# A dense matrix for 512 instead of 256 nodes in a graph convolution, summed in four parts a group, with expert weights loaded whole

## The chip, the cores and the metric

One core of a Trainium2 chip. The metric is the device time of one execution in microseconds; it was 1132.07 us before the change, the median of three runs (1131.81 to 1133.78).

## What is computed

A graph of 3125 nodes with 256 features each and 50,000 weighted edges, sorted by destination. Destinations are drawn as 3125 u², so low nodes receive far more edges than high ones.

```python
x = x + gnn(layernorm(x));  x = x + ffn(layernorm(x))
# gnn: ew = clip(|edge_weight|), deg = segment_sum(ew, dst) + 1, dis = rsqrt(deg); two layers of
xw = h @ W                                   # 256 x 256
agg = segment_sum(dis[src]*ew*dis[dst] * xw[src], dst) + dis²*xw + b
h = relu(layernorm(agg, g, be)) + h
# ffn: eight experts, softmax gates, all of them on every node
y = relu(bn(relu(bn(h @ W1[e] + b1[e])) @ W2[e] + b2[e])) @ Wo[e] + bo[e];  out = sum_e gate[e]*y
```

## The kernel before, in words

The nodes are 25 tiles of 128. The edges are 56 groups of 7 chunks, 128 edges to a chunk. A preparation computes the layer norm, the degrees from transposed edge lists, and `table[0]` = dis · (x W) in DRAM.

**Edge pass.** Groups are taken from the last to the first (`OG` of them, loop variable `i`, chunk `c`). For each chunk POOL gathers 128 source rows from the table into a ring of 14 places (`gathers`, L619, an indirect DMA; it may run 13 chunks ahead of PE), DVE builds a weighted one-hot of the destinations (`onehots`, L1438), and PE multiplies the two into `psE` (`edge`, L958). After seven chunks DVE adds `psE` to two adjacent tiles of `agg` (`take`, L1492). As edges are sorted, a block of tiles at the high end is complete after a known number of groups; `B1` lists the blocks of the first layer in order and `K1` the groups that each waits for. A finished block gets bias, clean-up and statistics (`conv` L1524, `clean_conv` L1531, `block_stats` L1501), a root on ACT and `block_rstd`, norm on ACT (L718), gain, relu and residual (L1542 to L1550), is transposed on PE (L1014), evicted by ACT (L739), multiplied by the second layer's W (`second_table`, L1024), evicted to `t2st` (L749) and stored as rows of `table[1]`; `own_rows` (L1568) copies them to `agg` as the start of the second layer's sums. The second pass can gather only when all of `table[1]` is stored.

**Dense matrix.** The first `FIRST` = 15 groups go to nodes below 256 only (`DT` = 2 tiles) and are not gathered. Their edges instead build a matrix A of weights, source by destination: `dense_A[128, 25, 256]`, used for both layers. For each of the 119 chunks of 17 groups ACT makes a wide one-hot of 25 · `SLAB[g]` columns in two passes (`wide_onehots`, L731 Abs and L733 Relu; 7 buffers), DVE a one-hot of the source within its tile (`dense_onehots`, L1446; 8 buffers), and PE multiplies them in float32 into `psH` or `psY` (`dense`, L980), up to 1000 columns and two banks to a chunk; after a group DVE adds the slab at a column offset from a register to A (`dense_take`, L1460). These chunks are spread over the first 27 groups of the edge loop. `apply_first` (L985) multiplies A by a copy of the table, 2 x 25 matmuls, in groups 28 to 32; `apply_second` (L985) by the new table rows, in groups 35 to 39 for the tiles of the first four blocks, the rest after the loop in two lots; `dense_add` (L1468) adds the product to `agg`.

**Experts.** `W1`, `W2`, `Wo` are each eight matrices, split in a high and a low half of 32 bits (`split_piece` L707 on ACT, `low_weights` L1555 on DVE, two experts to a piece). Twelve pieces come one after the other through two staging buffers (SP, `stage_piece` L460), each waiting until the piece two before is split. Blocks `B2` of the nodes then go through the experts (`hidden`, L1073 into `psH`; products into `psY`; L800, L803 on ACT; L1655, L1719 on DVE). The second edge pass is woven in between, chunk counts by `reach(k, e)`; the last of them fall in block 4 of 0 to 6.

Every engine's instruction order is written out by hand; waits are on semaphores, and a queue stops at the first wait that is not met. SP issues all plain DMAs in its order.

## Time and profile before

| what | value |
|---|---|
| median of the runs | 1132.07 us |
| the profiled execution's own time | 1133.44 us |
| its span, first to last instruction | 1131.3 us |
| mean granted TensorE clock | 0.946 |
| busy: PE, PE's weight loads, DVE, ACT, POOL | 985.9, 805.9, 779.0, 612.1, 610.6 us |
| matmuls | 5203 |
| gathers | 574, 1007 ns each on average |
| chain that ended last, by engine | PE 55%, DVE 20%, ACT 7%, POOL 6%, issue 6%, DMA 5% |

PE is TensorE's matmuls, DVE VectorE, ACT ScalarE, POOL GpSimd, SP SyncE. A float32 matmul leaves two records. A row of a timeline is its start, its length, engine, line, operation, written tile <- read tiles, shapes, count, and in brackets the idle time before it with what ended it. A row of the chain has start, length and what ran. Times in windows are from the span's start.

### The profile page before, as it was taken

What the parts mean: (1) busy time and instruction counts of PE and PEld (TensorE: products, weight loads), DVE (VectorE), ACT (ScalarE), POOL (GpSimd) and SP (SyncE); (2) the same over time, 40 slices, a digit from 0 to 9 for tenths busy, and PEclk for the clock granted to TensorE, in tenths of its full rate; (3) what the DMA queues carried; (4) which work ended last, traced back from release to release, by engine and by line L of the source; (5) the groups of instructions that cost most, each with busy time, mean ns of one, the idle gap of its engine ahead of it and who ended that gap; (6) DMA issues with size and microseconds to landing.
All of it is one profiled execution on the core that took longest, in us unless ns stands there. A gap on an engine that the chain in (4) does not pass through costs nothing.

```text
span 1131.3 us, 15890 instructions
## 1 busy us (share of the span) xinstructions
PE 985.9 (87%) x5203; PEld 805.9 (71%) x5203; DVE 779.0 (69%) x2032; ACT 612.1 (54%) x947; POOL 610.6 (54%) x651
## 2 busy tenths in 40 slices
PE   2942778999999898839789999999999999999898
PEld 1841546576656675628678888888888888887797
DVE  6885675857465757465676886878678687866654
ACT  3735566879997112013545545465554545566564
POOL 7304777777775777646725766567466656200000
PEclk9965899999999987978899999999999999999999
DMA  6209545444434545342313324223322422110000
GB/s 180 95 7 319 165 123 179 140 121 140 122 106 122 176 136 177 111 133 85 103 47 103 99 79 146 61 82 91 114 85 83 141 66 82 41 47 1 19 1 14
DMA packets 69455, 117.16 MB, mean 104 GB/s; under 512 B 11455, under 2 KB 50838, under 8 KB 69374
## 3 DMA queue, kind: packets, MB, share of 16 engines
q0 software_dynamic: 27552, 75.27, 23.0%
q1 hardware_dynamic: 41822, 40.87, 11.4%
q8 instruction: 44, 0.72, 0.3%
q14 instruction: 37, 0.30, 0.1%
HBM read 99.79 MB, written 16.31 MB: 103 GB/s over the span
## 4 chain that ended last, share of the span: by engine, by line
PE 55%; DVE 20%; ACT 7%; POOL 6%; issue 6%; DMA 5%; DVEq 0%; SPq 0%; ACTq 0%; POOLq 0%
PE psH L1073 18%; PE psE L958 13%; PE psY L1073 8%; POOL ring L619 6%; DMA ring<-table,srcs 4%; PE psH L980 4%; PE psY L980 4%; DVE onehot L1438 3%; ACT hid L800 3%; PE psY L985 2%; DVE hid_lo L1655 2%; DVE acc L1719 2%; PE psN L1024 2%; ACT hid_hi L803 1%; DVE stats L1501 1%
## 5 line engine op out<-in xcount | busy, mean ns | idle before, releaser
L619 POOL DMA_INDIRECT ring<-table,srcs x574 | 578.3, 1007 | 328.7 <-issue 171.8
L958 PE MATMUL psE<-ring,onehot 128*128 128x256 f32 x1148 | 302.4, 396 | 65.9 <-DMA ring<-table,srcs 57.8
L958 PEld LDWEIGHTS psE<-ring,onehot 128*128 128x128 f32 x1148 | 214.7, 196 | 134.7 <-issue 91.5
L800 ACT ACTIVATE hid<-psH,hid_b,hid_s 128x512 f32<-128x512 f32 (+2 forms) x224 | 162.8, 727 | 190.1 <-PE psH L1073 169.9
L1655 DVE TENSOR_TENSOR hid_lo<-hid,hid_hi 128x512 fp32r<-128x512 f32 (+2 forms) x224 | 140.1, 633 | 148.9 <-ACT hid_hi L803 148.6
L1438 DVE TENSOR_SCALAR onehot<-iota,dm,ew 128x128 f32<-128x128 f32 x574 | 158.9, 359 | 0.3 <-DVE agg L1406 0.3
L803 ACT ACTIVATE hid_hi<-hid 128x512 fp32r<-128x512 f32 (+2 forms) x224 | 131.3, 586 | 7.3
L1073 PE MATMUL psY<-w_hi,hid_hi 128*128 128x256 f32 x400 | 120.5, 301 | 13.5 <-DVE hid_lo L1655 13.5
L1492 DVE SCALAR_TENSOR_TENSOR agg<-psE,mask_lo,agg 128x256 f32 x82 | 39.4, 481 | 132.2 <-PE psE L958 130.1
L1073 PE MATMUL psY<-w_hi,hid_lo 128*128 128x256 f32 x400 | 113.9, 285 | 0.0
L1073 PE MATMUL psY<-w_lo,hid_hi 128*128 128x256 f32 x400 | 113.8, 284 | 0.0
L733 ACT ACTIVATE mid<-mid 128x1000 f32<-128x1000 f32 (+15 forms) x119 | 104.2, 875 | 4.1
L731 ACT ACTIVATE mid<-mid 128x1000 f32<-128x1000 f32 (+15 forms) x119 | 91.8, 771 | 22.6 <-PE psH L980 15.5
L1073 PE MATMUL psH<-hnT_hi,w_hi 128*128 128x512 f32 (+2 forms) x224 | 87.5, 391 | 5.3 <-ACT hid L800 5.3
L1073 PEld LDWEIGHTS psY<-w_hi,hid_hi 128*128 128x128 f32 x400 | 77.0, 192 | 19.4 <-DVE hid_lo L1655 18.3
L1073 PE MATMUL psH<-hid_hi,w_hi 128*128 128x512 f32 (+2 forms) x224 | 85.2, 380 | 5.0 <-DVE hid_lo L1655 5.0
L1719 DVE SCALAR_TENSOR_TENSOR acc<-psY,gate,acc 128x256 f32<-128x256 f32 x200 | 83.4, 476 | 5.9 <-PE psY L1073 4.5
L1073 PE MATMUL psH<-hnT_hi,w_lo 128*128 128x512 f32 (+2 forms) x224 | 85.1, 380 | 0.0
L1073 PE MATMUL psH<-hnT_lo,w_hi 128*128 128x512 f32 (+2 forms) x224 | 84.8, 379 | 0.0
L1073 PE MATMUL psH<-hid_hi,w_lo 128*128 128x512 f32 (+2 forms) x224 | 82.9, 370 | 0.0
L1073 PE MATMUL psH<-hid_lo,w_hi 128*128 128x512 f32 (+2 forms) x224 | 82.5, 368 | 0.0
L1073 PEld LDWEIGHTS psY<-w_lo,hid_hi 128*128 128x128 f32 x400 | 77.2, 193 | 0.7
(253 smaller groups left out, 1447.2 us busy)
## 6 DMA issues: line engine op xcount, KB each, us to landing
ring<-table,srcs POOLq DMA_INDIRECT x574, 2.8
acc<-in_L_ffn_W SPq DMA_DIRECT2D x16, 256.0 KB, 3.8
hn<-in_x SPq DMA_DIRECT2D x6, 512.0 KB, 7.8
normed<-hn SPq DMA_DIRECT2D x6, 512.0 KB, 3.2
table<-agg SPq DMA_DIRECT2D x6, 512.0 KB, 5.3
h_res<-resid SPq DMA_DIRECT2D x5, 512.0 KB, 5.0
h_res<-normed SPq DMA_DIRECT2D x4, 512.0 KB, 5.6
mid<-table SPq DMA_DIRECT2D x1, 2048.0 KB, 13.1
```

The source lines that it names most:

```text
L619: p.indirect_dma_start(ring[:, m % RING, :], None, table[layer], bass.IndirectOffsetOnAxis(ap=srcs[:, col:col + 1], axis=0)).then_inc(s_ga ...
L731: a.activation(oh, iota_d[:, 0:w], ACT.Abs, bias=nkey[:, q:q + 1]).then_inc(s_dense_abs, 1)
L733: a.activation(oh, oh, ACT.Relu, bias=ewd[:, q:q + 1], scale=newd[:, q:q + 1]).then_inc(s_dense_d, 1)
L800: a.activation(hid[:, m, 0:w], psH[:, m, 0:w], ACT.Relu, bias=hid_b[:, l, col:col + 1], scale=hid_s[:, l, col:col + 1]).then_inc(s_hid_fre ...
L803: a.activation(hid_hi[l][:, m, 0:w], hid[:, m, 0:w], ACT.Copy).then_inc(s_hid_hi, 1)
L958: q.matmul(psE[:, m % 2, 0:D], onehot[:, mc % RING, :], ring[:, mc % RING, :], start=c == 0, stop=c == C - 1).then_inc(s_used, 1)
L980: last = q.matmul(ps[:, first:end], one_hot_s[n % NS], one_hot_d[n % ND][:, first:end], start=c == 0, stop=c == C - 1)
L1073: last = q.matmul(ps, lhsT, rhs, start=start and i == 0, stop=stop and i == 2)
L1438: v.tensor_scalar(onehot[:, m % RING, :], iota[:, :], dm[:, col:col + 1], ew[:, col:col + 1], ALU.is_equal, ALU.mult).then_inc(s_oh, 1)
L1492: last = v.scalar_tensor_tensor(part, psE[:, m % 2, 0:D], mask[:, g:g + 1], part, ALU.mult, ALU.add)
L1655: v.tensor_tensor(hid_lo[l][:, m, 0:w], hid[:, m, 0:w], hid_hi[l][:, m, 0:w].bitcast(F32), ALU.subtract).then_inc(s_hid_lo, 1)
L1719: last = v.scalar_tensor_tensor(acc[par][:, t, :], psY[:, u, (t % 2) * D:(t % 2 + 1) * D], gate[par][:, t, e:e + 1], acc[par][:, t, :], AL ...
```

## The change

The dense matrix covers 512 nodes (`DT` = 4). It needs [128, 25, 512] and so lies over `hn` and the buffers after it that the preparation and later the experts use. FIRST becomes 21, so 35 groups are gathered in each layer (245 chunks instead of 287); the dense chunks become 168 (24 groups). A group is summed in four parts (chunks 0-1, 2-3, 4-5, 6), each with its own base column and width (3 to 20, so at most 500 columns and one bank), and each taken by DVE on its own. The dense chunks are spread over groups 0 to 21. `apply_first` is done tile by tile in groups 12-14, 16-18, 20-22 and 23-25 into `psH`; `apply_second` in groups 28 to 34 for 19 tiles, then five tiles and one. `B1` and `K1` are new, and DVE's and ACT's steps for a block that ends in the dense stretch are spread over chunks. The second edge pass is given out a little faster (`steps`). Weights are loaded eight matrices at a time into the memory of their low halves and split in place; the last four pieces are split after the loop.

```diff
-DT = 2
+DT = 4
+PARTS = [(0, 2), (2, 2), (4, 2), (6, 1)]
+NPART = len(PARTS)
+def width(first, n):
...
+    return min(512 // NT, ceil(N * (p * p - max(q, 0.0) ** 2)) + 2)
...
-NS = 8
-DENSE_STEPS = 27
-APPLY_FROM, APPLY_STEPS = 28, 5
-B1 = [(21, 4), (17, 4), (13, 4), (9, 4), (6, 3), (0, 2), (4, 2), (3, 1), (2, 1)]
-SLOT1 = [0, 0, 0, 0, 0, 0, 2, 0, 1]
+NS = 12
+B1 = [(21, 4), (17, 4), (13, 4), (0, 2), (9, 4), (2, 2), (7, 2), (5, 2), (4, 1)]
+SLOT1 = [0, 0, 0, 0, 0, 0, 2, 0, 2]
+K1 = [5, 10, 16, 20, 24, 28, 30, 33, OG]
+DENSE_STEPS = 22
+APPLY = {0: range(12, 15), 1: range(16, 19), 2: range(20, 23), 3: range(23, 26)}
+EARLY_BLOCKS, EARLY_FROM, EARLY_STEPS = 5, 28, 7
-LOW_AT = [1, 1, 6, 7, 28, 29, 30, 31, 34, 35, 36, 37]
+LOW_AT = [3, 4, 5, 6] + [CLOSED + n for n in range(2, 6)]
-    steps, step = 4 * NE - 2, NE * (k - 1) + e - 1
+    steps, step = 4 * NE - 6, NE * (k - 1) + e - 1
...
+    SPREAD = [k + 1 < DENSE_STEPS for k in K1]
@@ SP
+        def load_weights(t):
+            for e in range(NE):
+                sp.dma_start(raw[t][:, e, :, :], (W1, W2, Wo)[t][e]...).then_inc(s_raw_in[t][e // 2], 16)
-        stage_piece(0)
-        stage_piece(1)
+        load_weights(0)      (after the two copies of the table)
+            if i == DENSE_STEPS + 1:
+                sp.wait_ge(s_dense_used, DCH)
+                sp.wait_ge(s_dense_take, DG * NPART)
+                load_weights(1)
+            if i == CLOSED + 1:
+                sp.wait_ge(s_apply, len(DENSE_BLOCKS))
+                load_weights(2)
...
+        sp.wait_ge(s_dense_add, len(DENSE_BLOCKS) + 1)
+        load_x(0)
         sp.wait_ge(s_acc_clear, 1)
-        load_x(0)
@@ ACT
+        clear(0, half, half // 5)
...
+        act.wait_ge(s_cols, 4)
+        act.wait_ge(s_A_clear, 5)
+        clear(half, NT * DN, half // 5)
         act.sem_inc(s_early, 1)
...
             if t == 2:
-                act.wait_ge(s_apply, 1)
-            a.activation(w_hi[t][:, e:e + 2, :, :], stage[u], ACT.Copy)
+                act.wait_ge(s_apply, len(DENSE_BLOCKS) + 1)
+                act.wait_ge(s_own, NB1)
+                act.wait_ge(s_t2_out, 16 * NB1)
+            a.activation(w_hi[t][:, e:e + 2, :, :], raw[t][:, e:e + 2, :, :], ACT.Copy)
...
         norm(1, 0)
+        for piece in range(len(LOW_AT), PIECES):
+            split_piece(piece)
         root(NB1 + 2)
@@ PE
         def dense(n):
+            k = part_of(c)
+            p = g * NPART + k
-            if c == 0 and g >= 2:
-                pe.wait_ge(s_dense_take, g - 1)
+            if c == first and p >= 2:
+                pe.wait_ge(s_dense_take, p - 1)
-            ps = (psH_f, psY_f)[g % 2]
-            for first in range(0, w, 512):
...
+            q.matmul(psY[:, p % 2, 0:w], one_hot_s[n % NS], one_hot_d[n % ND][:, 0:w], start=c == first,
+                     stop=c == first + count - 1).then_inc(s_dense_used, 1)
...
             if EARLY_FROM <= i < EARLY_FROM + EARLY_STEPS:
                 if i == EARLY_FROM:
-                    pe.wait_ge(s_dense_add, 1)
-                    pe.wait_ge(s_own, 4)
-                    pe.wait_ge(s_take, i - 1)
+                    pe.wait_ge(s_dense_take, DG * NPART)
...
+                for m in range(at * n // EARLY_STEPS, (at + 1) * n // EARLY_STEPS):
+                    pe.wait_ge(s_own, 1 + [EARLY_TILES[m] in range(s, s + w) for s, w in B1].index(True))
+                    apply_second([EARLY_TILES[m]])
-        pe.wait_ge(s_own, 7)
+        pe.wait_ge(s_own, NB1 - 1)
         pe.wait_ge(s_take, OG)
         apply_second(LATE_TILES)
         transpose_h(NB1 - 1)
@@ DVE, preparation
-            pre(v.tensor_reduce(gext[:, 0:1], dstf, AX.X, ALU.min))
-            pre(v.tensor_reduce(gext[:, 1:2], inside, AX.X, ALU.max))
+            for i, (t, op) in enumerate(((dstf, ALU.min), (inside, ALU.max))):
+                o = i * NPART
+                pre(v.tensor_reduce(gext[:, o:o + 3], t[:, 0:6 * 128].rearrange("p (k n) -> p k n", k=3), AX.X, op))
+                pre(v.tensor_reduce(gext[:, o + 3:o + 4], t[:, 6 * 128:ROW], AX.X, op))
+                pre(v.tensor_reduce(gext[:, 2 * NPART + i:2 * NPART + i + 1], gext[:, o:o + NPART], AX.X, op))
...
+        for a in range(2):
+            pre(v.tensor_copy(parts[:, a, :, :], psY[:, 1, at:at + NPART * DG]...))
+        pre(v.tensor_tensor(r, gmin, low[:, :], ALU.max))
...
@@ DVE, edge loop
+            for c in range(C):
+                onehots(0, (i + 1) * C + c, (i + 1) * C + c + 1)
+                source_onehots(i + 1, c)
+                if i + c > 0:
+                    dense_takes(*next_to(i, c, -1))
+                    (SPREAD blocks: clean at chunk 1 of group K1, statistics at 3, rstd at 5,
+                     gain at chunk 1 of the next group, relu and residual at 4)
             take(0, i)
...
+                if i + 1 == K1[b] + 2 and not SPREAD[b]:
+                    gain_and_shift(0, b)
+                    relu_and_residual(0, b)
...
+        v.memset(acc[1][:, BT - 1, :], 0.0).then_inc(s_acc_clear, 1)
+        low_weights(8)
...
+                if k == 0 and e < 3:
+                    low_weights(9 + e)
```

## Rows read from the trace of the kernel before

**Rows 1.** The page: busy time with its share of the span, and instructions, by engine.
```profile
PE 985.9 (87%) x5203; PEld 805.9 (71%) x5203; DVE 779.0 (69%) x2032; ACT 612.1 (54%) x947; POOL 610.6 (54%) x651
```

**Rows 2.** By stretch: window, length, busy (count) of PE, PEld, DVE, ACT, POOL; clock, DMA.
```profile
294.00:360.00 66.00, 66.00 (x214) 39.70 (x213) 38.77 (x112) 60.58 (x59) 47.64 (x49) 1.00 0.41 122
...
590.00:991.00 401.00, 395.71 (x2173) 348.07 (x2172) 309.95 (x775) 210.66 (x317) 236.13 (x228) 0.99 0.31 91
```

**Rows 3.** All gathers: min/median/max length in ns, first and last start.
```profile
L619 POOL DMA_INDIRECT ring<-table,srcs x574: 940/946/2583, 98.4 to 974.3; - x192
```

**Rows 4.** POOL's timeline: one gather at 285 us, two gaps, the passage between layers.
```profile
285.38 0.94 POOL L619 DMA_INDIRECT ring<-table,srcs  x1 [0.30 <-issue]
...
353.69 0.94 POOL L619 DMA_INDIRECT ring<-table,srcs  x1 [2.03 <-PE psE L958]
...
363.90 0.94 POOL L619 DMA_INDIRECT ring<-table,srcs  x1 [5.48 <-PE psE L958]
...
475.84 0.95 POOL L619 DMA_INDIRECT ring<-table,srcs  x1 [0.30 <-PE psE L958]
493.23 1.04 POOL L619 DMA_INDIRECT ring<-table,srcs  x1 [16.44 <-DMA table<-t2st]
```

**Rows 5.** PE's timeline at 288 us and from 357 us.
```profile
288.78 1.03 PE L958 MATMUL psE<-ring,onehot 128*128 128x256 f32 x4
...
357.90 1.84 PE L980 MATMUL psH<-mid 128*128 128x512 f32 x4
359.58 3.62 PE L1024 MATMUL psN<-gW_sb,hT 128*128 128x256 f32 x16
```

**Rows 6.** The chain among the experts: e = 2 and e = 7 of blocks 4, 5.
```profile
928.76 2.87 PE psY L1073 x24
...
985.24 0.87 PE psN L1067 x8
986.11 2.87 PE psY L1073 x24
...
1018.70 2.86 PE psY L1073 x24
...
1065.05 3.14 PE psY L1073 x24
```

**Rows 7.** DVE from 95 to 500 us by shape: total us, mean ns of one.
```profile
L1460 DVE TENSOR_TENSOR hn<-hn,psH 128x350 f32 x1 | 0.5, 522 | 0.3 <-issue 0.3
...
L1555 DVE TENSOR_TENSOR w_lo<-acc,w_hi 128x1024 fp32r<-128x1024 f32 x12 | 14.5, 1216 | 0.0
```

**Rows 8.** DVE's timeline at 285 us.
```profile
285.04 1.89 DVE L1438 TENSOR_SCALAR onehot<-iota,dm,ew 128x128 f32<-128x128 f32 x7
286.84 0.86 DVE L1446 TENSOR_SCALAR mid<-iota,mid 128x128 f32<-128x128 f32 x4
```

**Rows 9.** ACT from 95 to 500 us by shape.
```profile
L733 ACT ACTIVATE mid<-mid 128x1000 f32<-128x1000 f32 x14 | 17.1, 1221 | 0.5
...
L733 ACT ACTIVATE mid<-mid 128x125 f32<-128x125 f32 x4 | 2.0, 492 | 0.1
```

**Rows 10.** The passage: timelines of DVE and PE from 479 to 503 us.
```profile
479.87 0.47 DVE L1492 SCALAR_TENSOR_TENSOR agg<-psE,mask_hi,agg 128x256 f32 x1
...
481.05 6.21 PE L985 MATMUL psY<-agg,hn 128*128 128x256 f32 x28
...
492.07 0.69 DVE L1468 TENSOR_TENSOR agg<-agg,psY 128x512 f32<-128x512 f32 x1 [2.09 <-PE psY L985]
...
502.81 0.69 DVE L1615 TENSOR_TENSOR acc<-acc,hc 128x512 f32<-128x512 f32 x1
```

**Rows 11.** Preparation: timelines of DVE and ACT.
```profile
69.23 0.22 DVE L1291 TENSOR_TENSOR gnum<-gnum,mask_hi 128x56 f32<-128x56 f32 x1
...
60.36 5.89 ACT L685 ACTIVATE hn<-hn 128x1280 f32<-128x1280 f32 x5
```

**Rows 12.** DMA issues: count, KB each, us to landing.
```profile
acc<-in_L_ffn_W SPq DMA_DIRECT2D x16, 256.0 KB, 3.8
```

More of the change, by code:

```diff
@@ L154, in limits, with lower_limits @@
     return lim
+def lower_limits():
+    return [float(T * sum(g >= n for n in TILE_GROUPS)) for g in range(G)]
 def runs(values):
@@ L1384, in _ @@
[L1384 to L1389 removed]
+        pre(v.tensor_copy(nkey[:, :, 0:C], by_group(dint)))
@@ L1665, in _ @@
         far_edges(1)
-        dense_add(2)
+        second = len(DENSE_BLOCKS) + 1
+        dense_add(second, psY_f, 0, sum(B2[0]))
+        dve.wait_ge(s_dense_add, second)
         conv(1, 0)
@@ L1669, in _ @@
         block_stats(B2[0][1], hc)
+        dense_add(second, psY_f, sum(B2[0]), DT)
         block_rstd(B2[0][1], s_stat, NB1 + 1)
```

424 lines of the change are left out of this document (243 added, 181 removed).

## The prediction

> **What bounds the kernel now.** Read first how busy each engine is: PE 87% of the span of 1131.3 us [rows 1]. Then by stretch: preparation to 98 us; the first edge pass to 480; a passage to 512; then the experts, with the second pass woven in until 991 us, where PE is busy for 395.7 of 401 us [rows 2]. So there an edge chunk costs its full PE time. In the first pass POOL sets the pace: 287 gathers between 98.4 and 475.84 us, each 0.95 us and 0.30 us of issue [rows 3, 4]. Without its two gaps at 353 and 363 us (2.03 and 5.48 us, 6.9 more than twice the usual 0.30) that is 1.29 us a gather. The gaps mark the one place where PE is the bound: the dense chunks are then 1000 columns wide, and from 294 to 360 us PE is busy without a break and ACT for 60.6 of 66 us [rows 2].
>
> **Prices on PE.** A record's length runs some 0.17 us over the next start, so I count from start to start: 1000 dense columns 1.68 us, and eight 256-wide float32 matmuls 3.45 us (3.62 less 0.17) [rows 5], 0.432 us each. An edge chunk and an apply matmul have that shape. Eight transposes take 0.87 us [rows 6]. These prices predict the old crowded stretch: groups 20 to 26 run from 288.78 to 359.58 us, 70.8 us. They hold 49 edge chunks (21.2 us), 31 dense chunks of 29,075 columns (48.8 us) and 0.9 us of transposes: 70.9 us. PE ran back to back; handshakes cost nothing.
>
> **First pass, after.** The loop has 35 groups instead of 41: 42 gathers fewer in each layer. Dense chunks go from 119 to 168, but narrower: 45,250 columns instead of 69,650, now in groups 0 to 21 at 7.64 a group. If gathers alone counted, the pass would lose 42 x 1.29 = 54 us. But the first apply doubles to 100 matmuls and moves from groups 28 to 32 into groups 12 to 25, on top of the widest chunks. PE in groups 12 to 21: 70 edge chunks 30.2 us; 29,150 columns 49.0 us; 67 apply matmuls 28.9 us; two blocks' transposes and tables 8.6 us; together 116.7 us, where POOL needs 70 x 1.29 = 90 us. POOL may run 13 chunks ahead and no more; the rest stalls it.
>
> DVE there: the take of a 350-wide part is 0.52 us [rows 7], 44 parts 23 us; edge and source one-hots at most 0.26 us each (7 in 1.80 us) [rows 8], 38 us; edge takes and two blocks' stages as before; some 90 us. It is level with PE only in groups 16 and 17, where block 2 adds its 12 us; for that I add 2 us. ACT: a pass is 0.39 us plus 0.83 us per 1000 columns [rows 9], so 76 pairs are at most 108 us, nearer 100 as its records overlap too, and 9 us of norms and evictions: just under PE. So groups 12 to 21 take 119 us.
>
> The clock of the pass: preparation grows by 3 us (below), so the first gather is at 101.4 and the 84th at 209.8; PE opens group 12 some 5 us later at 215 and ends group 21 at 334. POOL then stands 13 chunks ahead and needs 77 more: last gather at 433.3 us. From there to the end of the last take it was 4.5 us (475.84 to 480.34) [rows 4, 10]; PE's in-order waits for own rows and evictions in groups 28 to 34, where its work is 60 us against POOL's 63, another 2. The last take ends at 439.8 instead of 480.3: **-40.5 us**, of a possible 54.
>
> **Preparation.** DVE is the chain there. The change adds about 11 small instructions ahead of dis (reductions in parts and their joins, a multiply, two copies, a max with its conversions, a broadcast max), 0.2 to 0.3 us each by [rows 11]: 3 us; bounds 1 and 6. ACT clears a second half of the matrix, 5.9 us by the first [rows 11], ahead of its first wide one-hots. Cover: the first gather lands 7 us after issue, and groups 0 to 11 leave ACT spare. Without it, those 6 us.
>
> **Weights.** Eight loads of 256 KB go in a row, three times; one took 3.8 us [rows 12]. The first lot lies behind the table copies on SP, and ACT reads it in group 2; the others have two groups. SP's stores of h and table rows queue behind them and have a group of slack. Nothing, unless the copies are late: then ACT waits out of the seven one-hots that it is ahead.
>
> **Passage to the experts.** Count from the end of the last take (before: 480.34). Then block 7 was finished, and 14 late applies (481.05 to 487.09) just covered DVE's chain for the last tile [rows 10]. After, gain and relu of block 7 (two tiles, 4 x 0.72) come behind the last take, so PE, which waits for them, transposes at +2.9 and ends the table at +6.4. Behind it in PE's queue stand 12 matmuls of the last early share to +11.6, 20 late ones to +20.2, and only then the last tile's transposes, table and eviction (2.6 us, 487.09 to 489.7 before): +22.8. ACT's root for the last tile queues behind block 7's eviction, but its h is ready by +11.3, so PE ends last. Before, the same point was +9.35: **+13.4 us**, for the gathers and for dense_add alike. Bounds: 8 us if early shares fall before the wait, 16 if own rows come late.
>
> The second dense_add (0.69 us [rows 10]) and four weight splits on ACT (each at most its 1000-wide pass, 1.22 us [rows 9]) stand before the root, in ACT's 6 us between norm and root. Four low halves on DVE at 1.22 us [rows 7]: one under the logits, three in the first block, whose chain alternates between engines: +1.5 us (0 to 5). load_x(0) now follows dense_add; a load of its size took 3.8 us [rows 12], it is read 10.7 us after dense_add (492.07 to 502.81) [rows 10]: hidden; if not, 2 us.
>
> **Experts.** Of the 42 chunks, 11 fall in blocks 1 to 3 and one in block 4's start: 12 x 0.432 = 5.2 us. The other 30 leave e = 3 to 7 of block 4, where without edges PE meets gaps. From e = 2 to e = 7 block 4 took 57.35 us with 37 chunks, block 5 took 46.35 us with none [rows 6]; 7 chunks stay, so 11.0 - 3.0 = 8.0 us instead of 13. Together **-13.2 us** (10 to 18).
>
> **Sum.** 1131.3 - 40.5 + 13.4 + 1.5 - 13.2 = 1092.5 us of span; the profiled execution took 1133.44 us, 2.1 over its span and 1.4 above the median of 1132.07, so **1093 us**.
>
> One page speaks against this change. The row first: a gather at 285.38 us took 0.94 us while DVE ran seven one-hots [rows 4, 8]; the median of all is 0.946 [rows 3]. The Trainium skill's "SBUF — State Buffer", section "Who interferes with whom", says that tensor_scalar and copies from SBUF to SBUF can hold the port pair that GpSimd needs to write descriptors, so that gathers wait. By that rule, as an estimate, each of the 49 added source one-hots holds up one gather for its own length, and the sum comes out 13 us longer. The trace at 285 us does not agree.
>
> **The rivals.**
> The ring hides it (12%). If PE catches up within its 13 chunks, the last gather is at 101.4 + 244 x 1.29 = 416 us and the run 1076. For: the old stretch cost 6.9 us only. Against: PE's excess over POOL's pace is now 29 us and was 8.
> ACT or DVE becomes the bound (15%). If DVE's takes and ACT's waits for block statistics don't overlap PE, half of the 23 us of takes goes on top, 1105; with block stages in line 1120. For: ACT was 92% busy in the old stretch. Against: PE alone explained that stretch.
> Gathers slow down beside one-hots (6%): 49 more at 0.26 us [rows 8], each in the way of a gather, 13 us, 1106. For: single gathers take up to 2.58 us [rows 3]. Against: the one at 285 us.
> Slower than before (5%): psY's two banks. All 96 parts pass through them, and a take stands in DVE's queue behind one-hots. If every part stops PE for the take and two one-hots, 1.0 us, that is 96 us less 30 of spare in groups 0 to 11: 1159. It decides from 0.9 us for each of the 44 late parts. For: a sum was 7 chunks long and is 2. Against: PE has a part, 2.6 us, in hand.
> It doesn't run as meant (1%): a part spans more nodes than its width, and the flag sends everything to the general loops, 1400 rounds of 7 gathers a layer: over 20,000 us.
>
> **Numbers.** The forecast has 61%. The range, 1074 to 1112, takes in the ring rival, the milder form of the next and the bounds above. 0.2% is 2.3 us, about what a measurement of this kernel can tell. Faster: 61 + 12 + 15 + 6 = 94%. Of the 5 points of the two banks 1 is for a price at which they give back just the gain: no change 1%; slower 4 + 1 = 5%.
>
> **What would show it.** 490 gathers; gaps of POOL for PE between groups 13 and 22, 10 to 25 us in sum; PE busy without a break there for 119 us; the last first-pass gather near 433 us; some 26 us from the last take to the second pass's first gather (12.9 now, to 493.23 [rows 4, 10]), with PE's applies in them; the second half of block 4 8 us shorter. Wrong if POOL has no gaps there, if PE waits for takes, or if the median gather takes over 1.0 us.

## The result, and the profile after

The changed kernel takes **1114.99 us** (median of 4, 1112.27 to 1117.52) against 1132.71 us for the kernel before: a ratio of 0.984, 95% interval [0.982, 0.987], faster by 17.7 us. Measured a second time (e16 below) it took 1117.80 us, ratio 0.986 [0.984, 0.988]. The forecast was 39 us. The direction was right, the size less than half, and the time lies outside the range.

From the page of the changed kernel (busy time by engine, a group of instructions, DMA issues), and all its gathers (min/median/max length in ns, first and last start), beside [rows 1, 3, 12]:

```profile
PE 953.7 (85%) x5193; PEld 810.8 (73%) x5193; DVE 784.9 (70%) x2069; ACT 607.6 (54%) x1050; POOL 530.2 (48%) x567
...
L1049 PE MATMUL psY<-early_lo,early_hi 128*128 128x100 f32 (+17 forms) x336 | 111.5, 421 | 21.5 <-DVE dense_A L1563 21.5
...
early_lo<-in_L_ffn_W SPq DMA_DIRECT2D x16, 256.0 KB, 7.7
...
L665 POOL DMA_INDIRECT ring<-table,srcs x490: 940/946/2574, 103.0 to 914.1; - x164
```

84 gathers are gone and the median gather is what it was, 946 ns. What is new is in the second line: PE waits 21.5 us for DVE's takes of dense parts (L1563). The window view by stretch (columns as in [rows 2]) says where that happens:

```profile
150.00:224.00 74.00, 57.25 (x235) 45.71 (x234) 65.99 (x202) 62.85 (x126) 57.08 (x56) 0.91 0.42 125
220.92:351.13 130.21, 121.61 (x475) 89.89 (x475) 86.90 (x264) 97.20 (x163) 75.65 (x78) 0.97 0.36 107
```

The first row runs from PE's start of group 5 (150.46) to DVE's take of group 11 (223.1); PE itself opens group 12 at 220.92. DVE is busy for 66 of 74 us, ACT 63, PE only 57, and the granted clock is 0.91. The second is exactly groups 12 to 21, from PE's first edge matmul of group 12 to that of group 22: 130.2 us where 119 were forecast, and the granted clock is 0.97, not 1.

Milestones of the first pass. All are counted from the first gather of their run (which varies: 98.4 before, 103.0 in the profiled run of after, 99.8 to 103.0 in the others); a take is the start of DVE's first operation on the group, and "PE at 22" is the gather that the ring releases once PE has begun group 22:

```
                        take 11  take 16  take 18  take 21  PE at 22  last take | last take to: gather, dense_add
change (profiled)        120.2    176.6    205.7    244.3    249.4     354.0    |  27.5  27.3
change again (e16)       120.8    177.3    206.4    244.9    250.1     354.7    |  27.5  27.3
e1 four banks            121.2    178.6    207.2    245.7    250.9     355.8    |
e2 low halves later      118.4    175.5    206.4    244.9    250.1     356.0    |
e3 halved stages         126.5    186.8    211.6    251.2    254.8     359.6    |
e4 passage               121.4    177.9    205.6    244.1    249.3     353.1    |  21.3  21.7
e5 gain later            122.7    178.8    200.5    239.4    243.8     348.8    |  28.0  27.9
e6 less DVE work         118.1    175.6    203.2    241.7    246.9     353.2    |
e7 no apply              120.4    169.2    190.4    227.6    230.2     334.9    |
e8 together              119.2    175.5    198.4    237.3    241.7     347.8    |  23.0  23.3
e9 banks, less DVE       119.4    175.4    201.8    240.3    245.5     351.4    |
e10 half of ACT          120.7    177.2    207.2    245.7    250.9     355.6    |
e11 all three            116.9    172.7    199.9    238.4    243.6     349.7    |
e12 together, banks      118.5    174.6    196.4    235.3    239.7     345.4    |  22.7  23.1
e13 24 groups            118.9    174.2    193.9    233.5    236.6     353.1    |  26.6  26.4
e14 e12 on 24 groups     117.7    172.1    190.4    229.9    233.0     352.0    |  23.0  23.4
e15 finer waits          117.5    171.8    191.4    230.9    234.1     351.5    |  18.8  18.8
e17 e12, finer waits     118.0    174.1    197.3    236.2    240.6     347.8    |  19.3  18.8
```

Each row is one execution. How far to trust them is told by rows with the same instructions up to the last take: the change and e16 differ by 0.6 to 0.7 us up to the last take, e14 and e15 by 0.2 to 1.1, but e12 and e17 by 2.4 at the last take (345.4 and 347.8). So no difference of under some 2.5 us in this table is shown by itself. The profiled execution of e17 was moreover the slowest of its five, 1107.15 us against the median of 1100.00.

**How a stop looks.** PE's timeline at the longest one (start, length, operation, count; in brackets the idle time before it and what ended it):

```profile
286.64 0.60 PE L1029 MATMUL psE<-ring,onehot 128*128 128x256 f32 x2
291.23 0.98 PE L1049 MATMUL psY<-early_lo,early_hi 128*128 128x425 f32 x2 [4.00 <-DVE dense_A L1563]
292.05 0.65 PE L1029 MATMUL psE<-ring,onehot 128*128 128x256 f32 x2
292.49 1.62 PE L1049 MATMUL psY<-early_lo,early_hi 128*128 128x425 f32 x2
293.90 1.06 PE L1029 MATMUL psE<-ring,onehot 128*128 128x256 f32 x2
294.76 1.43 PE L1049 MATMUL psY<-early_lo,early_hi 128*128 128x425 f32 x2
296.03 0.60 PE L1029 MATMUL psE<-ring,onehot 128*128 128x256 f32 x2
296.46 0.88 PE L1049 MATMUL psY<-early_lo,early_hi 128*128 128x425 f32 x2
```

DVE and ACT at the same time in the same kernel:

```profile
284.31 0.57 DVE L1563 TENSOR_TENSOR dense_A<-dense_A,psY 128x400 f32 x1 [2.92 <-PE psY L1049]
287.63 1.23 DVE L1646 TENSOR_TENSOR hc<-hc,gvec 128x1024 f32<-128x1024 f32 x1 [2.75 <-ACT hc L781]
288.89 1.23 DVE L1647 TENSOR_TENSOR hc<-hc,gvec 128x1024 f32<-128x1024 f32 x1
...
290.61 0.56 DVE L1563 TENSOR_TENSOR dense_A<-dense_A,psY 128x400 f32 x1
```
```profile
284.21 0.65 ACT L795 ACTIVATE early_lo<-early_lo,early_hi 128x425 f32<-128x425 f32 x1 [3.13 <-PE psY L1049]
...
285.54 2.06 ACT L781 ACTIVATE hc<-hc,bnmr,brstd 128x256 f32<-128x256 f32 x4
```

Read it as one wait handed round three engines. ACT has its norm queued behind one-hots whose buffers PE must free, and waits 3.13 us for PE, which is in its apply matmuls. DVE has its gain queued ahead of a take, and waits 2.75 us for the norm. PE waits 4.00 us for the take. The window view of the three waits, in this order (columns as above):

```profile
281.08:284.21 3.13, 3.13 (x15) 2.55 (x14) 0.30 (x2) 0.00 (x0) 0.44 (x1) 1.00 0.03 5
284.88:287.63 2.75, 2.35 (x10) 1.42 (x8) 0.00 (x1) 2.74 (x6) 1.89 (x2) 1.00 0.34 95
287.24:291.23 3.99, 0.00 (x1) 0.00 (x1) 3.53 (x6) 3.89 (x7) 2.12 (x2) 1.00 0.23 68
```

In each of them at least one engine works: PE in the first, ACT and mostly PE in the second, DVE and ACT in the third. None of the three stretches has all engines idle. ACT's wait made the norm late, the late norm held up the gain, and the gain stood ahead of the take. After the stop PE runs at full pace for a moment and then at half: an edge chunk takes 0.86 us from start to start (293.90 to 294.76) instead of 0.43, a dense one 1.27 instead of 0.71. That is the lower of the two levels of the granted clock (1.2 against 2.4 GHz).

### The profile page after: what moved, and what is told of

Same layout as the page of the kernel before. It is cut to its first block, busy times and chain, and to the rows that moved or that the text cites. A ratio compares the mean times of both kernels' runs of the same rounds, so it can differ in the third digit from the quotient of the medians.

```text
span 1115.7 us, 16047 instructions
## 1 busy us (share of the span) xinstructions
PE 953.7 (85%) x5193; PEld 810.8 (73%) x5193; DVE 784.9 (70%) x2069; ACT 607.6 (54%) x1050; POOL 530.2 (48%) x567
## 4 chain that ended last, share of the span: by engine, by line
PE 54%; DVE 23%; ACT 10%; issue 6%; DMA 4%; POOL 3%; DVEq 1%; SPq 0%; ACTq 0%; POOLq 0%
PE psH L1145 17%; PE psE L1029 12%; PE psY L1145 8%; PE psY L1049 4%; ACT hid L869 4%; PE psH L1059 4%; PE psY L1069 3%; DMA ring<-table,srcs 3%; POOL ring L665 2%; DVE onehot L1533 2%; PE psN L1095 2%; DVE hid_lo L1778 2%; ACT hid_hi L872 2%; DVE acc L1849 2%; PE psN L1156 1%
## 5 line engine op out<-in xcount | busy, mean ns | idle before, releaser
L665 POOL DMA_INDIRECT ring<-table,srcs x490 | 496.0, 1012 | 348.0 <-PE psE L1029 160.9
L1029 PE MATMUL psE<-ring,onehot 128*128 128x256 f32 x980 | 261.1, 394 | 51.9 <-DMA ring<-table,srcs 49.4
L1029 PEld LDWEIGHTS psE<-ring,onehot 128*128 128x128 f32 x980 | 185.2, 196 | 99.7 <-issue 58.9
L1533 DVE TENSOR_SCALAR onehot<-iota,dm,ew 128x128 f32<-128x128 f32 x490 | 148.2, 355 | 1.5 <-issue 0.5
L1145 PE MATMUL psY<-w_hi,hid_hi 128*128 128x256 f32 x400 | 121.2, 303 | 20.0 <-DVE hid_lo L1778 20.0
L1049 PE MATMUL psY<-early_lo,early_hi 128*128 128x100 f32 (+17 forms) x336 | 111.5, 421 | 21.5 <-DVE dense_A L1563 21.5
L797 ACT ACTIVATE early_lo<-early_lo,early_hi 128x100 f32<-128x100 f32 (+17 forms) x168 | 102.8, 612 | 5.6
L795 ACT ACTIVATE early_lo<-early_lo,early_hi 128x100 f32<-128x100 f32 (+17 forms) x168 | 85.5, 509 | 34.1 <-PE psY L1049 33.4
L1049 PEld LDWEIGHTS psY<-early_lo,early_hi 128*128 128x128 f32 x336 | 66.4, 204 | 39.4 <-DVE dense_A L1563 29.0
```

Source lines behind the costliest of these rows:

```text
L665: p.indirect_dma_start(ring[:, m % RING, :], None, table[layer], bass.IndirectOffsetOnAxis(ap=srcs[:, col:col + 1], axis=0)).then_inc(s_ga ...
L795: a.activation(oh, iota_d[:, 0:w], ACT.Abs, bias=nkey[:, g, cc:cc + 1]).then_inc(s_dense_abs, 1)
L797: a.activation(oh, oh, ACT.Relu, bias=ewd[:, g, cc:cc + 1], scale=newd[:, g, cc:cc + 1]).then_inc(s_dense_d, 1)
L1029: q.matmul(psE[:, m % 2, 0:D], onehot[:, mc % RING, :], ring[:, mc % RING, :], start=c == 0, stop=c == C - 1).then_inc(s_used, 1)
L1049: q.matmul(psY[:, p % 2, 0:w], one_hot_s[n % NS], one_hot_d[n % ND][:, 0:w], start=c == first, stop=c == first + count - 1).then_inc(s_den ...
L1145: last = q.matmul(ps, lhsT, rhs, start=start and i == 0, stop=stop and i == 2)
```

## The experiments

The first theory (A) was that PE stands because a part sum has only two banks and its take queues behind long operations on DVE. Rival B: DVE simply has no time over in groups 5 to 11. Rival C: PE's own work in groups 12 to 21 decides, and what is lost before is made up.

**e1, four banks.** 

```diff
+FOUR = 12 * NPART
...
+def bank_of(p):
+    return p % 4 if p < FOUR else p % 2
...
-            if c == first and p >= 2:
-                pe.wait_ge(s_dense_take, p - 1)
+            if p == 2 and c == first:
+                pe.wait_ge(s_t1_raw, len(XP))
+            before = [m + 1 for m in range(p) if bank_of(m) == bank_of(p)]
+            if c == first and before:
+                pe.wait_ge(s_dense_take, before[-1])
...
-            q.matmul(psY[:, p % 2, 0:w], ...
+            q.matmul((psY, psH)[bank_of(p) // 2][:, bank_of(p) % 2, 0:w], ...
...
-                pe.wait_ge(s_dense_take, TILE_GROUPS[t] * NPART)
+                pe.wait_ge(s_dense_take, max(TILE_GROUPS[t] * NPART, FOUR))
...
```

DVE's take reads from the same four banks. From group 12 on there are two banks as before.

> The change with one thing altered: in groups 0 to 11 the part sums go through four PSUM banks (psY's two and psH's two, which nobody uses before group 12) instead of two. The changed kernel's median is 1114.99 us. Theory A (two banks and takes queued in DVE behind block stages stop PE, 14.7 us of it before group 12): PE's waits for dense takes before group 12 fall from 14.7 us to under 3, the take of group 11 moves from 223.1 to 211 to 215 us, and the run takes 1103 to 1108 us. Theory B (DVE has no time over in groups 5 to 11, it is busy for 66.0 of 74 us, so depth buys nothing): PE waits for source one-hots or late takes instead, the take of group 11 stays within 3 us, run 1112 to 1116. Theory C (PE's own work in groups 12 to 21 and the ring decide the end, what is lost earlier is made up): take of group 11 earlier, last take unchanged within 3 us, run 1112 to 1116.

Measured: 1118.87 us, ratio 0.987 [0.984, 0.991]. PE's waits in this kernel from 160 to 224 us (engine, line, what it waited for; us, times, longest):

```profile
PE psE L1034 <- DMA ring<-table,srcs: 7.3, 10, 1.8
PE psY L1057 <- DVE dense_A L1571: 6.2, 2, 5.5
```

The stops for takes fell, though not under the 3 us of A, and nothing came sooner: take 11 at 121.2 us, and the median lies above what any of the three expected. PE ran ahead, first to the gathers' pace, and then stood once for 5.5 us, because DVE was that far behind. A falls as an explanation of the time lost before group 12. For groups 12 to 21, where psH holds the first apply and the part sums keep two banks, e1 says nothing.

**e2, low halves later.** `LOW_AT = [3, 4, 5, 6] + ...` becomes `[22, 23, 24, 25] + ...`.

> The change with one thing altered: the first four low halves of the weights (DVE 1.22 us each, with their splits on ACT) move from groups 3 to 6 to groups 22 to 25, where DVE is busy for 36 of 56 us. Theory A (takes queued behind long operations): the waits behind them go, some 2 to 3 us, run 1111 to 1113. Theory B (DVE's total work in groups 5 to 11 decides): 4 x 1.22 = 4.9 us off the stretch to group 11, run 1109 to 1111. Theory C: no change, 1113 to 1117.

Measured: 1116.59 us, ratio 0.985 [0.982, 0.989]; the time that C expected. Take 11 came at 118.4, 1.8 us earlier, but groups 16 and 17 gave it back (take 16 to 18: 30.9 us against 29.1): over groups 12 to 21 (216.60 to 349.40 us) the granted clock is 0.95 here and 0.97 in the change.

**e3, stages in halves.**

```diff
-                    if SPREAD[b] and (i, c) == (K1[b], 1):
-                        clean_conv(n, o)
+                    if SPREAD[b] and i == K1[b] and c < 2:
+                        clean_conv(halves[c][1], halves[c][0])
...
-                    if SPREAD[b] and (i, c) == (K1[b] + 1, 1):
-                        gain_and_shift(0, b)
+                    if SPREAD[b] and i == K1[b] + 1 and c in (2, 3):
+                        gain_and_shift(0, b, halves[c - 2])
...
```

> The change with one thing altered: the LayerNorm stages of first-pass blocks that run beside dense chunks (clean, statistics, gain and shift, ReLU and residual) are issued in two halves of two tiles each, a half to a chunk slot, and gain and shift two slots later, so that ACT's norm is done; DVE's work is the same or a little more. Theory A (a take waits behind a whole stage of 2.4 us, and once behind ACT's norm): PE's waits for dense takes fall from 21.5 us to 8 to 14, run 1105 to 1110. Theory B (DVE's total work decides): 1114 to 1118, since each halved operation pays its fixed part twice. Theory C: no change.

Measured: 1119.67 us, ratio 0.989 [0.985, 0.992], 4.7 us slower than the change's first median and 1.9 than its second. Take 11 came 6 us later (126.5), in the direction of B: more operations on a full DVE. PE's waits for takes grew to 24.8 us instead of falling to 8 to 14. But take 16 to 18 fell to 24.8 us.

**e4, the passage.** In PE's queue of each group from 28 to 34 the early share moves ahead of the block's transposes and table; in group 34 that is block 7's. Then:

```diff
-        apply_second(LATE_TILES)
-        transpose_h(NB1 - 1)
-        second_table(NB1 - 1)
+        apply_second(LATE_TILES[:2])
+        transpose_h(NB1 - 1)
+        apply_second(LATE_TILES[2:4])
+        second_table(NB1 - 1)
+        apply_second(LATE_TILES[4:])
```

> The change with one thing altered, in the passage to the experts: in PE's queue the 12 applies of group 34's early share stand before block 7's transposes instead of after them, and the last tile's transposes and table are placed among the 20 late applies instead of behind them. My account of the passage (32 applies, 14.0 us, stand in PE's queue ahead of the last tile): from the last take to the second pass's first gather falls from 27.5 us to 17 to 20, to dense_add from 27.3 to 22 to 25, run 3 to 5 us less, 1110 to 1112. Rival (block 0 waits for the weights' splits and low halves, not for dense_add): the passage is shorter but the first FFN matmul or block 0's end does not move, run 1113 to 1116.

Measured: 1114.09 us, ratio 0.985 [0.981, 0.990], too wide to tell 5 us; the trace tells it. The chain of the changed kernel in the passage (start, length, what):

```profile
459.95 0.70 DVE hc L1654
...
460.70 1.13 PE psN L1085 x4
...
462.59 3.75 PE psN L1095 x8
466.35 13.97 PE psY L1069 x64
480.32 0.23 PE psH L1085 x2
...
485.12 0.70 DVE agg L1573
```

and of e4:

```profile
454.21 5.18 PE psY L1069 x24
459.39 0.45 PE psN L1085 x4
...
460.61 1.98 PE psN L1095 x8
...
465.19 3.72 PE psY L1069 x16
468.91 0.22 PE psH L1085 x2
469.13 3.46 PE psY L1069 x16
472.59 0.86 PE psH L1095 x4
473.45 3.47 PE psY L1069 x16
476.92 0.02 issue
476.94 0.70 DVE agg L1575
```

64 records are 32 matmuls: the 32 applies of the forecast, 13.97 us, stand ahead of the last tile. Filling the time in which PE waited for block 7 took 6.1 us off the way to the gathers and 5.5 off that to dense_add. Note the table: 3.75 us in the changed kernel, 1.98 in e4, the same eight records; the four transposes ahead of it 1.13 and 0.45. In the first PE had stood idle for 3.85 us before the transposes (456.85 to 460.70), in the second it came from 24 apply records without a break.

**e5, gain two slots later.** The part of e3 that helped, alone:

```diff
-                    if SPREAD[b] and (i, c) == (K1[b] + 1, 1):
+                    if SPREAD[b] and (i, c) == (K1[b] + 1, 3):
                         gain_and_shift(0, b)
-                    if SPREAD[b] and (i, c) == (K1[b] + 1, 4):
+                    if SPREAD[b] and (i, c) == (K1[b] + 1, 6):
                         relu_and_residual(0, b)
```

> The change with one thing altered: in first-pass blocks that run beside dense chunks, gain and shift comes two chunk slots later in DVE's queue and ReLU and residual two slots later, whole as before. In the changed kernel DVE waited 2.75 us for ACT's norm in group 17 with a take behind it, PE then stood for 4.00 us, and groups 16 to 18 took 29.1 us from take to take. In e3 the halved stages with this shift made that 24.8 us and lost 6 us in groups 10 to 12. Theory B2 (DVE full in groups 5 to 11; a closed loop of waits PE, take, norm, one-hot buffers in groups 16 and 17): take 16 to take 18 some 25 us, groups 10 to 12 as in the changed kernel (18.2 us), last take 3 to 5 us earlier. Rival (the halving brought the gain of e3, not the shift): no difference.

Measured: 1110.62 us in a single run. Take 16 to 18 took 21.7 us, 7.4 less; take 11 came 2.5 us later, PE at 22 5.6 us earlier and the last take 5.2. The same place on PE in e5, without the stop:

```profile
287.34 0.59 PE L1029 MATMUL psE<-ring,onehot 128*128 128x256 f32 x2
287.77 0.88 PE L1049 MATMUL psY<-early_lo,early_hi 128*128 128x425 f32 x2
288.49 0.59 PE L1029 MATMUL psE<-ring,onehot 128*128 128x256 f32 x2
288.92 0.88 PE L1049 MATMUL psY<-early_lo,early_hi 128*128 128x425 f32 x2
...
291.92 3.62 PE L1059 MATMUL psH<-early_lo,dense_A 128*128 128x256 f32 x16
```

So the order in DVE's queue made the stop: with the gain two slots later the wait no longer reaches PE. Group 17, from PE's first edge matmul of it to that of group 18, shrank from 17.7 to 11.8 us: 4.0 are the stop, and most of the other 1.9 the half clock behind it. The stops for takes did not go in sum (21.2 us in the first pass against 21.5); before group 12 they grew from 12.9 to 16.4 us, and PE opened that group only 1.6 us later, counted from the first gather. Groups 12 to 21 in e5:

```profile
222.52:345.46 122.94, 118.12 (x475) 88.01 (x475) 87.03 (x261) 96.27 (x162) 75.09 (x76) 1.00 0.38 109
```

Of the 7.3 us less, 3.8 are idle time of PE (4.8 us instead of 8.6) and the rest the clock, 1.00 instead of 0.97. Not all of the latter is the edit's: group 16 has a stop of 2.36 us for a take in both kernels, followed by half clock in the change (275.38 to 278.80 us, granted clock 0.50) and not in e5, nor in e4, which doesn't touch that stretch.

**e6, less work for DVE.** e2, and the two clean operations of these blocks left out.

> Leaves out the clean step (two operations, 1.24 us each for four tiles) of the first-pass blocks that run beside dense chunks, and has the low halves of the weights in groups 22 to 25 as e2. Between the take of group 4 and that of group 11 that is 2 x 2.5 + 3 to 4 x 1.22, some 9 us less for DVE. Theory B (DVE is full in groups 5 to 11 and sets PE's lateness there): first gather to take 11 falls from 120.1 us to 111 to 114, and the last take comes 6 to 9 us earlier than in the changed kernel, counted from the first gather. Rival (depth or PE's own work): under 3 us.

Measured: 1114.83 us in a single run; take 11 at 118.1, 2.1 us earlier, last take 0.8. The forecast of B (111 to 114) is missed: DVE's sum alone is not what holds groups 5 to 11.

**e7, the first apply left out.**

```diff
-            for j in range(first, end):
+            kept = [j for j in range(first, end) if t == 3 or j in (0, NT - 1)]
+            for j in kept:
                 last = q.matmul(psH_f[:, t * D:(t + 1) * D], dense_A[:, j, t * T:(t + 1) * T], t1_copy[j], ...
```

> Leaves out 69 of the 75 matmuls of the first apply for the first three tiles (62 of them in groups 12 to 21, 62 x 0.432 = 26.8 us of PE). Theory PE (in groups 12 to 21 PE's own work is the bound, and the ring has no slack): take 11 to take 21 falls from 124.1 us to 98 to 102, and the last take comes 22 to 27 us earlier. Rival (ACT or DVE would hold it next, ACT is busy for 95 of 123 us there): it falls by less than 15 us.

Measured: 1098.59 us in a single run. Take 11 to take 21 took 107.2 us instead of 124.1, and the last take came 19.1 us earlier. So PE's work is the largest single term there, but of 26.8 us taken away 10 came back by the takes, between what I expected of either theory. Counted at PE, groups 12 to 21 took 110.4 us (218.80 to 329.20) instead of 130.2, so 7 came back: PE stood for 12.5 us instead of 8.6 (3.98 us in group 17, as before, and a new stop of 3.35 us), and the granted clock was 0.94 instead of 0.97.

**e8, together.** e2, e4, e5, and ACT's norm placed right behind the statistics (at chunk 5 of group K1 instead of the group's end).

> The change with four things altered together: low halves later (e2), gain and shift later (e5) with ACT's norm right behind the statistics, and the passage of e4. If each is worth what the traces say (1.7 + 4 + 6 us): 1102 to 1106 us against 1114.99. If the gains don't add up, because the granted clock or the ring takes them back: 1108 to 1113.

Measured: 1109.67 us, ratio 0.979 [0.977, 0.982]: the gains don't add up in full. The norm's earlier place did not bring take 11 forward, 119.2 us against 118.4 in e2.

**e9, e10, e11: who else holds groups 5 to 11?** e9 is e1 and e6 at once. In e10 ACT's second pass in groups 0 to 11 is cut (`oh = oh[:, 0:8]` ahead of it) and, in the first expert block, the low halves stand at `e in (1, 3, 5)` instead of `e < 3`. e11 is e9 with the cut of e10.

> e1 and e6 at once: four banks before group 12, the clean step of the blocks beside dense chunks left out, low halves of the weights later. Alone, four banks brought PE's stops for takes from 14.7 to 6.2 us before group 12 without an earlier end, and 9 us less DVE work brought 2 us. Theory D (each stop is a burst of DVE stages that two banks can't bridge; DVE catches up only if it has time over): with both, the stops before group 12 go, and the take of group 11 comes 113 to 116 us after the first gather instead of 120.2; last take 5 to 8 us earlier, counted from the first gather. Rival E (ACT, without a gap from 196 to 222 us, holds PE next): take 11 stays at 117 to 120 us.

> Two edits in separate stretches. First: the second of ACT's two passes over a dense one-hot is cut to 8 columns in groups 0 to 11 (this leaves the weights of these one-hots out), some 0.3 us less for each of 84 chunks, 25 us of ACT. Theory E (ACT bound before group 12): take 11 comes 5 us or more earlier. Theory D: under 2 us. Second: in the first expert block the three low halves of the weights stand beside experts 1, 3 and 5 instead of 0, 1 and 2. If they cost block 0 its 3.1 us by lying in a row in DVE's chain, the block's 87.5 us become 85 to 86; if it is their work whatever its place, no change.

> e9 and the first edit of e10 at once: four banks, 9 us less DVE, 25 us less ACT before group 12. What is left then is the gathers' pace: the 84 gathers of these groups take 84 x 1.29 = 108.4 us and the last lands some 2.8 us after issue. Take 11 at 112 to 114 us after the first gather if D or E or both hold; if it stays at 117 or more, something that neither names holds it.

Measured, a single run each: 1113.58, 1119.65 and 1109.77 us; take 11 at 119.4, 120.7 and 116.9. ACT alone is nothing, and so falls E; D (113 to 116) falls too, and e11 lies far from the 112 to 114 of both, at the edge of "something that neither names". e9 has no stop of over 0.4 us for a take up to this one:

```profile
207.67 0.67 PE L1034 MATMUL psE<-ring,onehot 128*128 128x256 f32 x2
215.60 1.37 PE L1057 MATMUL psY<-early_lo,early_hi 128*128 128x300 f32 x2 [7.25 <-DVE dense_A L1571]
```

and DVE before it:

```profile
206.99 0.18 DVE L1256 RECIPROCAL brstd<-brstd 128x4 f32<-128x4 f32 x1 [1.36 <-ACT brstd L779]
...
212.10 1.23 DVE L1654 TENSOR_TENSOR hc<-hc,gvec 128x1024 f32<-128x1024 f32 x1 [0.91 <-ACT hc L786]
213.36 1.23 DVE L1655 TENSOR_TENSOR hc<-hc,gvec 128x1024 f32<-128x1024 f32 x1
...
215.08 0.46 DVE L1571 TENSOR_TENSOR dense_A<-dense_A,psY 128x300 f32 x1
```

Depth lets PE run to the end of what DVE has done and lose in one stop what it lost before in several. What DVE goes through there is a serial chain, with two round trips to ACT (root and norm), and both of them queue behind ACT's one-hots. With all three loads lightened take 11 comes 3.3 us earlier and PE at 22 comes 5.8 earlier. That this chain is what holds take 11 is a reading of the timelines: no run takes it away, and e8, which shortens one of its trips, gained nothing there. What the low halves do in block 0 is not their place: counted from the block's first psY matmul to that of the next, its 87.4 us became 88.4.

**e12, e8 with four banks.**

> e8 (low halves later, norm sooner and gain later, the passage reordered) with the four banks of e1 as well. Theory D: with two banks' worth more depth beside less DVE work, 2 to 4 us less than e8's 1109.67. Otherwise the same as e8 within 1.5 us.

Measured: 1107.28 us, ratio 0.977 [0.975, 0.979]; against e8's interval that decides nothing, and its last take, 2.4 us earlier than e8's, is no proof either: e17, with the same first pass as e12, has it at 347.8 us, as e8.

**e13, the same work over 24 groups.** 

```diff
-K1 = [5, 10, 16, 20, 24, 28, 30, 33, OG]
-DENSE_STEPS = 22
-APPLY = {0: range(12, 15), 1: range(16, 19), 2: range(20, 23), 3: range(23, 26)}
+K1 = [5, 10, 16, 21, 24, 28, 30, 33, OG]
+DENSE_STEPS = 24
+APPLY = {0: range(12, 15), 1: range(17, 20), 2: range(21, 24), 3: range(24, 27)}
```

> The change with one thing altered: the same dense chunks and parts spread over 24 groups instead of 22 (7 chunks a group), the first apply a group later for three of its tiles, block (0, 2) at group 21. Nothing is taken away on any engine. Theory F (what failed in my forecast is how much of PE's, DVE's and ACT's work meets in one stretch: each waits in turn for the other two, and PE's stops are followed by half clock): the stretch thins out, POOL's loss of 33.8 us falls to 22 to 27, the last take comes 7 to 11 us earlier counted from the first gather, run 1104 to 1109. Rival (PE's own work alone, which is the same in sum and only ends later): last take within 3 us, run 1112 to 1117.

Measured: 1115.96 us, ratio 0.985 [0.983, 0.987]. PE was at group 22 at 236.6 us instead of 249.4, but the last take came at 353.1 instead of 354.0: POOL's loss against 1.29 us a gather was 32.9 us instead of 33.8. What was moved out of groups 12 to 21 had to be done in groups 22 to 26, and POOL stood for PE there instead. Theory F falls and the rival is right: where no engine is freed, the end does not move.

**e14, e15, e16, e17.** e14 is e12 on 24 groups. e15 is e14 with the wait for all own rows ahead of the late applies replaced by one for each block, and with three of the five late tiles instead of two ahead of the last tile's transposes:

```diff
-        pe.wait_ge(s_own, NB1 - 1)
+        def late(tiles):
+            for j in tiles:
+                pe.wait_ge(s_own, 1 + [j in range(s, s + w) for s, w in B1].index(True))
+                apply_second([j])
+
         pe.wait_ge(s_take, OG)
-        apply_second(LATE_TILES[:2])
+        late(LATE_TILES[:3])
...
```

e16 is the change itself; e17 is e12 with the waits of e15.

> e12 (four banks, low halves later, norm sooner and gain later, passage reordered: 1107.28 us) with the 24 groups of e13. Theory F: another 4 to 8 us, 1099 to 1103. Rival (both take away the same loss): 1105 to 1108.

> e14 with the late applies waiting for each block's own rows by themselves, instead of for the last of them: in e12 PE stood for 2.62 us for those before the first of its late applies. Passage 1.5 to 2.6 us shorter, run 1 to 3 us below e14; rival: DVE's chain for the last tile holds the passage and nothing changes.

> The change itself once more, on the chip and in the rounds of e13 to e15, so that their differences to it come from one sitting. 1112 to 1118 us.

> e12 with the finer waits of e15, on 22 groups again: e15 and e14 lost 6.6 us of the first pass to e12 (last take 352.0 against 345.4 us after the first gather), and the finer waits took 4.2 us off the passage (from 23.0 to 18.8). Both kept: last take at 345 to 346, passage 18.5 to 19.5, 1099 to 1104 us, below the change (1114.99 and 1117.80 in two sittings) and below the kernel before.

Measured: e14 1112.22 us, ratio 0.981 [0.978, 0.983]; e15 1102.60, 0.973 [0.971, 0.975]; e16 1117.80, 0.986 [0.984, 0.988]; **e17 1100.00 us, 0.970 [0.969, 0.972]**. e14 missed both of its forecasts: the 24 groups cost e12 6.6 us of the first pass. In e15 the passage went from 23.0 to 18.8 us, more than the 2.62 us stop. The rest I put down to the applies' better spread around the last tile; no run separates the two edits. e15 lies 9.6 us below e14, and 4.6 of these are the way to dense_add. The rest is mostly not the edit but the clock. Block 1 of the experts and the last interval of block 4 (from PE's first psY matmul of expert 7 to that of block 5), first in e14, then in e15:

```profile
597.22:698.96 101.74, 99.71 (x537) 87.40 (x535) 75.02 (x188) 52.19 (x79) 62.05 (x62) 0.97 0.32 95
963.37:983.74 20.37, 18.55 (x85) 16.29 (x85) 7.68 (x20) 9.23 (x15) 0.00 (x0) 0.76 0.20 65
...
591.64:690.15 98.51, 96.52 (x536) 84.92 (x535) 75.02 (x188) 52.09 (x79) 62.02 (x62) 1.00 0.33 98
952.99:970.30 17.31, 15.49 (x85) 13.66 (x86) 7.67 (x20) 9.17 (x15) 0.00 (x0) 0.91 0.23 77
```

The same work takes 3.2 and 3.1 us more where the granted clock is 0.97 for 1.00 and 0.76 for 0.91. From dense_add to the end e14 takes 637.0 us at a clock of 0.95, e15 628.3 at 0.97. So a difference of several us between two medians can be the clock of the experts' stretch.

e17 beats both kernels: 15 us and more below the change, 33 below the kernel before. In its profiled execution, the slow one, the first pass did not keep e12's last take (347.8 instead of 345 to 346), and dense_add to the end took 636.9 us.

## Why the prediction was wrong

By its own steps, in the profiled execution, whose span is 1115.7 us against 1092.5 forecast: **23.2 us too few**.

- **Preparation**: first gather 102.98, forecast 101.4, +1.6. The other traces have 99.8 to 103.0; the term was right.
- **The gathers' pace**: 1.29 us held. The 85th, group 12's first, came 108.5 us after the first (84 x 1.29 = 108.4), at 211.5.
- **"PE opens group 12 some 5 us later at 215"**: it opened at 220.92, +4.3 beyond preparation. I had counted groups 0 to 11 as spare and never summed DVE there. DVE was busy for 66.0 of 74 us in groups 5 to 11 and PE stood 12.9 us for takes before 220.92 (14.7 with the stop that ends at 223.27, which is already in group 12; my expectation of e1 put that one in the wrong place). A second term I had overlooked: the granted clock was 0.90 over PE's groups 5 to 11 (150.46 to 220.92 us), some 7 us, against 0.97 over 64.9 us, some 2, in the same groups before. No single load holds the stretch (take 11 moves by at most 2.1 us in e1, e2, e6, e9 and e10). That it is DVE's serial stage chain with its trips through ACT's queue fits the timelines and is not shown. The gathers themselves lost nothing there: what was lost was the ring's lead.
- **"So groups 12 to 21 take 119 us"**: 130.2, +11.2. This is the step that failed, and within it the last term. The 116.7 us of PE work was nearly right (0.43 us an edge chunk, 0.55 for 325 columns, 3.46 for eight applies; 66 applies, not 67): e5 has it at full clock, 118.1 us busy. The "2 us for DVE" was 8.6 us of stops (1.76 at 223.27, 6.8 in the rest). And a term was missing, the clock: it was 0.50 in 275.38 to 278.80 and in 292.45 to 295.87 and 1.00 in the rest, which costs 3.4 us. 118.1 + 8.6 + 3.4 = 130.1. Of the stops e5 shows the cause of the longest, 4.0 us; the others were not taken away one by one. Against 1.29 us a gather POOL lost 33.8 us in the pass, where 10 to 25 us of gaps were forecast. I had written "PE has a part, 2.6 us, in hand" against the rival of the two banks; a block stage with its wait for ACT is 5.2 us long (284.9 to 290.1), twice that.
- **The end of the pass**: the last gather starts at 451.54 and the last take ends at 457.87, 6.3 us later, forecast 6.5. Right. Between PE's start of group 22 and the last gather another 1.1 us was lost. Together the first pass ended at 457.87 instead of 439.8, +18.1: a gain of 22.5 instead of 40.5.
- **The passage**: +13.4 us forecast; +14.6 measured to the gathers (27.5 against 12.9) and +15.5 to dense_add (27.25 against 11.73). The mechanism, 32 applies in PE's queue ahead of the last tile, was right, and e4 shows it. The rest is half clock: the table took 3.75 us for 1.98, the transposes before it 1.13 for 0.45.
- **Low weights and experts**: from dense_add to the end 630.6 us after, 639.2 before: -8.6, forecast -11.7. Counted from the first psY matmul of a block to that of the next: blocks 1 to 3 gave 4.8 (forecast 4.8). Block 4 gave 5.7 instead of 8.4, and 1.5 of the 2.7 missing are the clock of its last interval, 17.48 us at 0.91 against 15.97 at 1.00 before. Block 0 cost 3.0 and its start came 1.5 nearer to dense_add, together the forecast 1.5. Blocks 5 and 6, which I had left out, cost 0.4.

The sum of the misses: 18.1 + 2.1 in the passage + 3.1 = 23.3.

Of the rivals, "ACT or DVE becomes the bound" was nearest, and its two prices, 1105 and 1120, enclose the result; that they do is in part luck, as neither has a term for the clock. Its condition ("if DVE's takes and ACT's waits for block statistics don't overlap PE") is what the timelines show in part; its chance of 15% was too low, because I argued against it from a stretch of the old kernel that had no block stage of DVE standing ahead of a take with a deadline of 2.6 us. The two banks as such are excluded by e1 for the time before group 12; for groups 12 to 21, where the 8.6 us of stops stand, no run has more banks, and that rival stays untested. Gathers beside one-hots did not slow down: the median is 946 ns in both kernels, and the mean of the first pass 992 ns after and 990 before. The Trainium skill's "SBUF — State Buffer", section "Who interferes with whom", says that copies and tensor_scalar operations can hold the port pair that GpSimd needs; the trace of neither kernel shows it.

That PE's work is the largest part of the rest is shown by e7, and that spreading it over more groups gains nothing, by e13. What remains open: the split of the 4.3 us before group 12 among DVE, ACT and the clock, and why block 0 is 3.0 us longer at the same clock (0.94 in both kernels). That the blocks' last intervals vary by 1.5 to 3 us between executions of the same code is the granted clock, as the rows of e14 and e15 show; why it differs between executions is open.

## What to carry to other kernels

When a sum is cut into more parts, the take of each gets a deadline of one part's length, and everything that stands ahead of it in its engine's queue must be shorter than that, its waits for other engines included: list the longest operations and round trips in that queue, not its busy share. A stop can be handed round three engines with at least one of them always at work, so no busy share shows it: ask of each wait what the engine waited for had itself waited for just before. Price a stop of the matmul engine at more than its length. And before a difference between two runs is put down to an edit, compare the granted clock of the same stretch in both.

## What was not expected of the hardware

A stop of PE of 2 to 4 us was often followed by some 2 to 4 us in which every matmul took twice as long, at the lower of the two clock levels: behind the 4.00 us stop at 291.23 (granted clock 0.83 from 290 to 300 us), behind the 2.70 us stop at 202.87 and the 2.16 at 213.17 (0.50 from 204 to 206 and from 215 to 217 us). Not always: behind the 1.76 us stop at 223.27, and in e5 behind the 2.36 at 276.89, the clock stayed at 1, while the same 2.36 us stop in the change, at 274.78, was followed by it. The price is up to 1.9 us on top of a 4.0 us stop in group 17 (e5) and 1.8 us on the table in the passage, where the window view gives a granted clock of 0.50 over those 3.7 us and of 1.00 over e4's 2.0. The Trainium skill's "TensorE: Matmul & The Clock Gate", section "HAM oscillation — how this bites in real kernels", says that a matmul loop which waits for data starts each time at half rate and pays for it again; this trace agrees in kind, for stops between engines that I had priced at their length alone.

A weight load of 256 KB took 7.7 us here and 3.8 before [rows 12], with eight issued in a row instead of two. It stayed hidden.
